# q and k projections as float32r products of split operands, one root in the second preparation, and another order of the jobs

## The chip, the core and the metric

The kernel runs on one core of one Trainium2 chip, as one program. The metric is device time in microseconds (us) of that core. A core has TensorE (PE: matmuls; its weight loads are listed as PEld), VectorE (DVE), ScalarE (ACT), GpSimd (POOL) and SyncE (SP, which here only issues DMAs). Matmuls write to PSUM, which has eight banks of 128 x 512 float32; VectorE and ScalarE read it, GpSimd can't.

## The reference, cut to what matters

```python
x = x + L0_xattn(layernorm(x), ctx, ...)   # 16 heads, rotary
x = x + L0_ffn(layernorm(x), ...)          # 8 attention experts, gated top 2
x = x + L1_xattn(layernorm(x), ctx, ...)   # layernorms x again, with pre_g, pre_b; 8 heads
x = x + L1_ffn(layernorm(x), ...)          # three layers of +1/-1 weights
# L0_ffn, for each of the 8 experts:
q = x @ qw.T + qb; k = x @ kw.T + kb; v = x @ vw.T + vb      # 256 wide, 16 heads of 16
o = softmax(q k^T / 4) v
acc = acc + (o @ ow.T + ob) * gate
```

x is 4 sequences of 512 tokens of 256. Every expert is computed for every token; a router gives the gates. L1_xattn normalises its input, which is already a layernorm of x, once more: (x - m) / sqrt(v + eps), twice.

## The kernel before, in words

The stages run one after the other, each in a block that ends when all engines are through: `prepare_stage` (line 112), which layernorms and transposes x and the context; the first context attention; `layernorm_stage` (line 258); `expert_stage` (line 853); `prepare_stage` again; the second context attention; `sign_stage` (line 1417), the last, whose matmuls have float32r operands, an exact high part and the rest of a number (line 1462).

**The expert stage** works through 32 pairs of an expert and a sequence (pair m: expert m // 4, sequence m % 4). Per pair:

- `project`, four jobs (q and k, each in two halves of 128 features). A job is four float32 matmuls of 256 tokens into the shared PSUM bank SH (line 1111); a float32 matmul is two records in the trace, so a job has eight. ScalarE adds the bias (`project_taken`, line 1183), GpSimd makes the high part and the rest (`project_high`, line 1343; `split_low`, line 1350), and SyncE moves them into the layout by heads (`move_split`, twelve DMAs, line 939).
- `maxima`, 32 jobs: two scores matmuls that use half of the rows of the array each (line 1061); VectorE takes the largest of each row (line 1221). `max_split` (lines 1232, 1234), `row_max` (a transpose on TensorE, line 1099), `max_taken` (ScalarE) and `move_max` (SyncE) put the split maxima beside q, as two further rows.
- `attend`, 32 jobs: the transposed scores with the maxima taken off (line 1075); ScalarE takes the exponential (line 1174).
- `values`, 16 jobs: four products side by side in the array (line 1091). `evacuate`, `move_out`, `invert`, `keep` and `spread` carry sums and results over ScalarE, SyncE, VectorE and DMAs to `norm` on GpSimd (lines 1374, 1381), which starts with the output bias times the gates (lines 1360, 1365, once per pair).
- `project_v` (line 1123) and `add` (line 1138), two jobs each; VectorE adds the products to x.

`maxima` and `attend` share three slots of two PSUM banks in turn; `project`, `project_v`, `add` and `row_max` share the single bank SH, each after the evacuation of the one before.

**The order** is a list written out, `PLAN` (line 699): one round of steps, each with an offset that says which pair it works on in that round. Every engine runs through the same list and executes its own steps in that order, waiting on semaphores; only the order on each engine counts, and the offsets of different engines may differ by whole rounds. `round_steps` (line 757) puts the router's steps in and moves the first pairs' projections. TensorE's steps of one round are, with m maxima, a attend, V values, P a piece of project, Q of project_v, A of add, T row_max:

```
mVamVamVmaaVmaAAAmamAVmaVamaVmTamVamaPPPPamaVmaPPPPamaVamVamaVQmamQQQammTaVmamQQQQmaVmamAAAAmaaVVammPPPPmamPPamPPa
```

Weights are loaded ahead: `ExpertWeights.load_first` (line 847) in the layernorm stage, later ones by `load_qk` (line 982), which waits until ScalarE has taken the fourth projection of an expert's last pair, and in `move_out`. All of the output biases (1 MB) come with the first `move_max`.

**The second preparation** is `prepare_stage` with rounds == 2: VectorE normalises x, takes the moments of the result, ScalarE four further roots, VectorE normalises again; TensorE transposes, and ScalarE evacuates with pre_g and pre_b as scale and bias (line 231). The context is done between.

## Time and profile before

| | us |
|---|---|
| median of three runs (lowest, highest) | 2286.74 (2281.0, 2287.39) |
| the profiled execution | 2284.45 |
| its span, first to last instruction | 2282.7 |
| busy: PE, DVE, ACT, POOL | 2153.9, 1620.6, 1434.8, 682.1 |
| first matmul of the expert stage, first of the second attention | 174.77, 1992.22 |

The span is cut by what runs in it: first attention to about 165, experts to 1966, second preparation to 1992, second attention and the last stage to the end. In a group's row the number behind the bar is busy time, then the mean of one in ns, then the idle time of the engine just before them, and what ended it. A matmul's recorded end is modelled, and matmuls overlap, so what a job takes is read from its start to the start of the next.

### The profile page before, as it was taken

The numbers are of one execution on the slowest core, as the hardware profiler recorded it, in microseconds if no ns is written. First come the engines' busy times: TensorE is split into PE (matmuls) and PEld (weight loads), VectorE is DVE, ScalarE is ACT, GpSimd is POOL, SyncE is SP. The second block draws the span as 40 slices with busy tenths as digits, with TensorE's granted clock in tenths as the row PEclk, the third lists the DMA queues.
The fourth block names the chain that finished last, engine by engine and source line by source line (L and its number), as shares of the span: only waits on it lengthen the run. The fifth ranks groups of instructions, "written<-read, shape, count | busy, mean of one in ns | idle before, by whom it ended". The sixth has DMA issues, their size and how long they took to land. (4 is left out here: it accounts for less than half of the span.)

```text
span 2282.7 us, 33574 instructions
## 1 busy us (share of the span) xinstructions
PE 2153.9 (94%) x12708; PEld 1142.7 (50%) x12708; DVE 1620.6 (71%) x2073; ACT 1434.8 (63%) x1766; POOL 682.1 (30%) x606
## 2 busy tenths in 40 slices
PE   6988899999999999999999999999999999397999
PEld 3676444444444444444444444444444433265887
DVE  5657777777777777777777777777777773575432
ACT  2432467777776777777777777777777768245542
POOL 2312033333333343333333333333333332022000
PEclk9989799999999999999999999999999989698999
DMA  2003122222222222222222223222222220100000
GB/s 72 1 19 108 55 92 87 77 79 96 89 90 82 99 77 78 89 92 91 88 98 77 79 77 109 88 84 80 96 79 83 81 73 27 68 1 1 10 10 19
DMA packets 99833, 159.82 MB, mean 70 GB/s; under 512 B 27464, under 2 KB 27848, under 8 KB 99144
## 3 DMA queue, kind: packets, MB, share of 16 engines
q1 hardware_dynamic: 99672, 157.67, 20.2%
q8 instruction: 101, 1.65, 0.3%
q14 instruction: 60, 0.49, 0.1%
HBM read 33.74 MB, written 3.15 MB: 16 GB/s over the span
## 5 line engine op out<-in xcount | busy, mean ns | idle before, releaser
L1221 DVE TENSOR_REDUCE experts_nmx<-ps 128x2 f32<-128x1024 f32 x1024 | 1228.9, 1223 | 373.2 <-PE ps L1061 373.1
L1174 ACT ACTIVATE experts_prob<-ps 128x1024 f32<-128x1024 f32 x1024 | 1020.1, 1024 | 363.1 <-PE ps L1075 359.4
L1091 PE MATMUL ps<-experts_prob,experts_vs 128*32 128x512 f32 x4096 | 543.7, 609 | 2.0 <-ACT experts_out_sb L1210 1.0
L1061 PE MATMUL ps<-experts_ks,experts_qs 48*128 48x512 f32 x2048 | 446.3, 443 | 12.2 <-DVE experts_nmx L1221 9.1
L1075 PE MATMUL ps<-experts_qs,experts_ks 50*128 50x512 f32 x2048 | 445.9, 443 | 11.1 <-DVE experts_nmx L1221 5.5
L1075 PEld LDWEIGHTS ps<-experts_qs,experts_ks 50*128 50x128 f32 x2048 | 193.1, 186 | 293.5 <-issue 169.7
L1061 PEld LDWEIGHTS ps<-experts_ks,experts_qs 48*128 48x128 f32 x2048 | 194.9, 187 | 274.9 <-issue 120.6
L1350 POOL TENSOR_TENSOR experts_parts<-experts_raw,experts_parts 128x512 fp32r<-128x512 f32 x128 | 163.5, 1279 | 525.1 <-PE ps L1075 525.1
L1111 PE MATMUL ps<-main_xnT,expert_weights_wqk 128*128 128x256 f32 x1024 | 266.5, 399 | 4.4 <-ACT experts_raw L1183 2.9
L1111 PEld LDWEIGHTS ps<-main_xnT,expert_weights_wqk 128*128 128x128 f32 x1024 | 183.5, 191 | 77.5 <-issue 42.9
L1374 POOL TENSOR_TENSOR experts_nd<-experts_nd 128x512 f32<-128x512 f32 x64 | 81.8, 1278 | 351.6 <-DMA experts_nd<-kept 341.1
L1091 PEld LDWEIGHTS ps<-experts_prob,experts_vs 128*32 128x32 f32 x4096 | 84.4, 108 | 188.7 <-issue 174.5
L1343 POOL CAST experts_parts<-experts_raw 128x512 fp32r<-128x512 f32 x128 | 75.1, 614 | 327.2 <-DMA experts_ks<-experts_parts 278.0
L1138 PE MATMUL ps<-expert_weights_wo,experts_onT 128*128 128x256 f32 x512 | 139.5, 406 | 14.0 <-POOL experts_onT L1381 13.0
L1123 PE MATMUL ps<-expert_weights_wv,main_xnT 128*128 128x256 f32 x512 | 137.8, 403 | 0.0
L1183 ACT ACTIVATE experts_raw<-ps,expert_weights_wqk 128x512 f32<-128x512 f32 x128 | 87.6, 684 | 65.2 <-PE ps L1111 61.8
L1462 PE MATMUL ps<-sign_hp,main_w 128*128 128x512 f32 x512 | 123.0, 393 | 0.0
L1138 PEld LDWEIGHTS ps<-expert_weights_wo,experts_onT 128*128 128x128 f32 x512 | 91.6, 194 | 58.3 <-issue 47.4
L1123 PEld LDWEIGHTS ps<-expert_weights_wv,main_xnT 128*128 128x128 f32 x512 | 90.4, 191 | 58.0 <-issue 48.9
L1360 POOL TENSOR_SCALAR experts_gated<-experts_ob,main_gates 128x256 f32<-128x256 f32 x128 | 116.1, 922 | 0.1
L1597 DVE TENSOR_TENSOR sign_hp<-main_xnT,sign_hp 128x512 fp32r<-128x512 f32 x64 | 44.3, 692 | 96.9 <-ACT sign_hp L1558 96.9
L1462 PEld LDWEIGHTS ps<-sign_hp,main_w 128*128 128x128 f32 x512 | 96.0, 188 | 21.1
(174 smaller groups left out, 1633.1 us busy)
## 6 DMA issues: line engine op xcount, KB each, us to landing
experts_qs<-experts_parts SPq DMA_DIRECT2D x384, 128.0 KB, 2.8
experts_ks<-experts_parts SPq DMA_DIRECT2D x384, 128.0 KB, 2.8
experts_nd<-experts_out_sb SPq DMA_DIRECT2D x128, 128.0 KB
experts_nd<-kept SPq DMA_DIRECT2D x128, 128.0 KB
expert_weights_wqk<-in_e_qk SPq DMA_DIRECT2D x8, 514.0 KB, 4.1
experts_qs<-experts_nm SPq DMA_DIRECT2D x256, 8.0 KB
main_x<-in_x SPq DMA_DIRECT2D x4, 512.0 KB, 6.7
expert_weights_wv<-in_e_v SPq DMA_DIRECT2D x8, 256.0 KB, 4.2
```

The lines of the kernel that those rows point to most:

```text
L1061: last = nc.tensor.matmul(pair_of("maxima", m, a)[:, j, :], qs[m % 2][rows, slot, q * P:(q + 1) * P], ks[m % 2][rows, slot, :], start=True ...
L1075: last = nc.tensor.matmul(pair_of("attend", m, a)[:, j, :], ks[m % 2][rows, 2 * g + p, k * P:(k + 1) * P], qs[m % 2][rows, 2 * g + p, :], ...
L1091: last = nc.tensor.matmul(OUT[32 * j:32 * (j + 1), :], vs[m % 2][:, k, G4 * g + j, :, :].rearrange("p d a -> p (d a)"), prob[:, k, j, :], ...
L1111: last = nc.tensor.matmul(SH[:, half * n:(half + 1) * n], wqk[:, col:col + P], t.xnT[:, kc, tok:tok + n], start=kc == 0, stop=kc == KC - 1)
L1123: last = nc.tensor.matmul(SH[:, tile * D:(tile + 1) * D], t.xnT[:, kc, tok:tok + P], wv[m // B % 2][:, kc * D:(kc + 1) * D], start=kc == 0 ...
L1138: last = nc.tensor.matmul(SH[:, tile * D:(tile + 1) * D], onT[:, kc, q * P:(q + 1) * P], wo[m // B % 2][:, kc * D:(kc + 1) * D], start=kc ...
L1174: nc.scalar.activation(prob[:, k, 2 * p:2 * p + 2, :], pair_of("attend", m, a), ACT.Exp, scale=DH ** -0.5)\
L1183: nc.scalar.activation(raw[:, a % 2, :], SH, ACT.Identity, bias=bias).then_inc(raw_ready, 1)
L1221: nc.vector.tensor_reduce(nmx[:, q, :, slot], pair_of("maxima", m, a), AX.X, ALU.max, negate=True)\
L1350: nc.gpsimd.tensor_tensor(parts[:, a % 2, 1, :], raw[:, a % 2, :], parts[:, a % 2, 0, :].bitcast(F32), ALU.subtract)\
L1360: last = nc.gpsimd.tensor_scalar(gated[:, k, :], ob[:, m // B, :], t.gates[:, m // B, m % B * TB + k:m % B * TB + k + 1], None, ALU.mult)
L1462: last = nc.tensor.matmul(target, w[:, k, c * P:(c + 1) * P], src[:, part, k, :], start=k == 0 and part == 0, stop=k == n - 1 and part == 1)
```

## The change

- A `project` job becomes six matmuls with float32r operands of 512 tokens: high weights by high x, high weights by the rest of x, the rest of the weights by high x, two chunks of 128 each. It comes in three pieces.
- The operands are split by GpSimd: a pair's tokens in `split_x`, an expert's weights in `split_w` (a cast and a subtraction each). Both wait until TensorE has done the fourth projection of the pair before. The first weights and the first sequence are split in the layernorm stage, the sequence by ScalarE (cast) and VectorE (subtraction).
- Raw q and k weights go into the buffer `gated`, which is also that of the bias products (`biases`) and of the router's scratch (`choice`); `load_qk` waits for an earlier pair's bias (`biased`) where it waited for `raw_ready`. Projection biases have a buffer and a load of their own; output biases are loaded expert by expert, seven of the eight loads in `move_out`.
- The second preparation has a function of its own. One root, of v (1 + eps) + eps^2, takes the place of two layernorms in a row; VectorE evacuates half of the transposed tiles, and the mask, which that attention does not use, is not loaded.
- `PLAN` is another list. TensorE's steps of one round, in the same letters, with the pair offsets of `project` now 3 and 4:

```
maaVmaVmamTamVmamPPPamVamaVamVammAAAAamVamQQQQaamVVmamVamPamPPammQQQQmamAAAAammVaVamaVaTmaVmamPPPmaaPPPamaVamV
```

In it the jobs 2, 3, 0 and 1 of `project` follow in this order; the third run of P is the second part of job 3, the fourth is job 0 of the next pair. GpSimd's order in a round is, with the pair relative to one p: high and low of job 0 of p, norm 0 of p - 3, high and low of job 1 of p, norm 1 of p - 3, split_x of p + 1, high and low of job 2 of p, split_w if p is an expert's last pair, high and low of job 3 of p. SyncE's `load_qk` of p stands behind `move_split` of the first half of p and ahead of a `move_out`.

The diff, cut to its core:

```diff
+def prepare_again(nc, t, io, name, ahead):
...
+        @block.scalar
+        def _(act):
+
+            nc.scalar.activation(t.std[:], t.x_mv[:, :, 1], ACT.Sqrt, bias=t.eps2, scale=1 + EPS).then_inc(std_ready, 1)
+            act.wait_ge(c_var, 1)
+            nc.scalar.activation(c_dev[:, 0, :], c_mv[:, :, 1], ACT.Sqrt, bias=t.eps).then_inc(c_std, 1)
+            act.wait_ge(pre_in, 16)
+            for b in range(B):
+                act.wait_ge(turned, b + 1)
+                nc.scalar.activation(t.xnT[:, 0, b * S:(b + 1) * S], x_bank(b, 0), ACT.Identity, bias=t.pre[:, 1, 0:1],
+                                     scale=t.pre[:, 0, 0:1])
+                if b == 0:
+                    for c in range(KC):
+                        act.wait_ge(c_turned, c + 1)
+                        src = t.ps[:, c, 0:NCTX]
+                        nc.scalar.copy(t.ctxT[:, c, :], src).then_inc(c_kept, 1)
+                        act.wait_ge(c_kept, c + 1)
+                        kept = t.ctxT[:, c, :].rearrange("p (b k) -> p b k", b=B)
+                        nc.scalar.copy(t.ctxT2[:, c, :, :, :], bcast(kept, 2, 2)).then_inc(c_taken, 1)
+                if b == 1:
+                    for c in range(KC):
+                        act.wait_ge(c_turned, KC + c + 1)
+                        nc.scalar.activation(t.ctxnT[:, c, :], t.ps[:, KC + c, 0:NCTX], ACT.Identity,
+                                             bias=t.pre[:, 1, c:c + 1], scale=t.pre[:, 0, c:c + 1]).then_inc(c_taken, 1)
...
+            def kept(b):
+
+                dve.wait_ge(turned, b + 1)
+                nc.vector.tensor_scalar(t.xnT[:, 1, b * S:(b + 1) * S], x_bank(b, 1), t.pre[:, 0, 1:2], t.pre[:, 1, 1:2],
+                                        ALU.mult, ALU.add)
+
+            dve.wait_ge(std_ready, 1)
+            steps.did(nc.vector.reciprocal(t.rstd[:], t.std[:]))
+            steps.wait()
+            for b in range(2):
+                normalise(nc, t, b, xn, t.x, t.x_mv).then_inc(xn_ready, 1)
+            dve.wait_ge(ctx_in, 16)
+            for i in range(NCTX // P):
+                steps.did(nc.vector.bn_stats(c_stats[:, i, :], cx[:, i, :]))
+            steps.wait()
+            for i in range(NCTX // P):
+                last = nc.vector.bn_aggr(c_mv[:, i, :], c_stats[:, i, :])
+            last.then_inc(c_var, 1)
+            normalise(nc, t, 2, xn, t.x, t.x_mv).then_inc(xn_ready, 1)
+            dve.wait_ge(c_std, 1)
+            steps.did(nc.vector.reciprocal(c_dev[:, 1, :], c_dev[:, 0, :]))
+            steps.wait()
+            for i in range(NCTX // P):
+                last = nc.vector.tensor_scalar(cn[:, i, :], cx[:, i, :], c_mv[:, i, 0:1], c_dev[:, 1, i:i + 1],
+                                               ALU.subtract, ALU.mult)
+            last.then_inc(c_normed, 1)
+            normalise(nc, t, 3, xn, t.x, t.x_mv).then_inc(xn_ready, 1)
+            dve.wait_ge(pre_in, 16)
+            for b in range(B):
+                kept(b)
...
+            turn_x(0)
+            pe.wait_ge(ctx_in, 16)
+            turn_ctx(0, cx)
+            turn_x(1)
+            pe.wait_ge(c_normed, 1)
+            turn_ctx(1, cn)
+            for b in range(2, B):
+
+                pe.wait_ge(c_taken, KC * (b - 1))
+                turn_x(b)
...
+        @block.gpsimd
+        def _(pool):
+            weights.split(nc, pool, 0)
...
+            dve.wait_ge(kept, 1)
+            dve.wait_ge(weights.xh_made, 1)
+            nc.vector.tensor_tensor(weights.xl[:], t.xnT[:, :, 0:S], weights.xh[:].bitcast(F32), ALU.subtract)\
+                .then_inc(weights.x_split, 1)
...
+                if b == 0:
+                    last.then_inc(kept, 1)
+                    nc.scalar.copy(weights.xh[:], t.ps[:, 0:KC, :]).then_inc(weights.xh_made, 1)
...
-FIRST_AFTER = {("maxima", 0, 2): ("project", 1, 0), ("maxima", 0, 5): ("project", 1, 1),
-               ("maxima", 0, 8): ("project_v", 0, 0), ("maxima", 0, 10): ("project_v", 0, 1)}
+FIRST_AFTER = {("project_taken", 0, 3): [("values_taken", 0, 0), ("values_taken", 0, 1)],
+               ("project", 0, 3, 2): [("project_v", 0, 0), ("project_v", 0, 1)],
+               ("maxima", 0, 4): [("project", 1, 0), ("project_taken", 1, 0)],
+               ("maxima", 0, 6): [("project", 1, 1), ("project_taken", 1, 1)]}
...
     def load_first(self, sp):
-        for buffer, src, semaphore in ((self.wqk, self.io["e_qk"][0], self.wqk_in), (self.wv[0], self.io["e_v"][0], self.wv_in),
-                                       (self.wo[0], self.io["e_o"][0], self.wo_in), (self.vb, self.io["e_vb"], self.vb_in)):
-            sp.dma_start(buffer[:], src).then_inc(semaphore, 16)
+        for buffer, src, semaphore in ((self.gated[:], self.io["e_qk"][0], self.wqk_in),
+                                       (self.wv[0][:], self.io["e_v"][0], self.wv_in),
+                                       (self.wo[0][:], self.io["e_o"][0], self.wo_in),
+                                       (self.qkb[:], self.io["e_qkb"], self.b_in), (self.vb[:], self.io["e_vb"], self.b_in)):
+            sp.dma_start(buffer, src).then_inc(semaphore, 16)
+
+    def split(self, nc, pool, e):
+
+        raw = self.gated[:]
+        pool.wait_ge(self.wqk_in, 16 * (e + 1))
+        nc.gpsimd.tensor_copy(self.w_high[:], raw).then_inc(self.wh_made, 1)
+        pool.wait_ge(self.wh_made, e + 1)
+        nc.gpsimd.tensor_tensor(self.w_low[:], raw, self.w_high[:].bitcast(F32), ALU.subtract).then_inc(self.w_split, 1)
...
+                        r.wait(biased, lambda m: m + 1, m - 2)
+                    load(wv[(m // B + 1) % 2][:], io["e_v"][m // B + 1], wv_in)
+                    load(wo[(m // B + 1) % 2][:], io["e_o"][m // B + 1], wo_in)
+                    load(ob[:, (m // B + 1) % 2, :], io["ob"][:, m // B + 1, :], ob_in)
...
-                    r.wait(raw_ready, project_count, m, 3)
-                    load(wqk, io["e_qk"][m // B + 1], wqk_in)
+                    r.wait(biased, lambda m: BIASED_BEFORE[m] + 1, m)
+                    load(gated[:], io["e_qk"][m // B + 1], wqk_in)
...
-                (c, w), (half, kc) = divmod(a, 2), divmod(i, 2)
+                c, w = divmod(a, 2)
                 if i == 0:
                     shared(r, "project", m, a)
-                    if m % B == 0 and a == 0:
-                        r.wait(wqk_in, lambda m: 16 * (m // B + 1), m)
-                col = ((w * KC + c) * KC + kc) * P
-                tok, n = (m % B) * S + half * S // 2, S // 2
-                last = nc.tensor.matmul(SH[:, half * n:(half + 1) * n], wqk[:, col:col + P], t.xnT[:, kc, tok:tok + n],
-                                        start=kc == 0, stop=kc == KC - 1)
-                if i == PIECES - 1:
+                    if a == 0:
+                        r.wait(x_split, lambda m: m + 1, m)
+                        if m % B == 0:
+                            r.wait(w_split, lambda m: m // B + 1, m)
+                weights, x = ((w_high, xh), (w_high, xl), (w_low, xh))[i]
+                for kc in range(KC):
+                    col = ((w * KC + c) * KC + kc) * P
+                    last = nc.tensor.matmul(SH, weights[:, col:col + P], x[:, kc, :], start=i == 0 and kc == 0,
+                                            stop=i == 2 and kc == KC - 1)
+                if i == PIECES["project"] - 1:
...
+            def split_x(r, m, _):
+                if m == 0:
+                    return
+
+                r.wait(misc_made, misc_count, m - 1, "project", 3)
+                x = t.xnT[:, :, (m % B) * S:(m % B + 1) * S]
+                nc.gpsimd.tensor_copy(xh[:], x).then_inc(xh_made, 1)
+                r.wait(xh_made, lambda m: m + 1, m)
+                nc.gpsimd.tensor_tensor(xl[:], x, xh[:].bitcast(F32), ALU.subtract).then_inc(x_split, 1)
+
+            def split_w(r, m, _):
+                if m % B == B - 1 and m < PAIRS - 1:
+                    r.wait(misc_made, misc_count, m, "project", 3)
+                    weights.split(nc, pool, m // B + 1)
```

## Rows read from the trace of the kernel before

**Rows 1.** Stretches: busy us (count) of PE, PEld, DVE, ACT, POOL; clock, DMA share, GB/s
```profile
360.00:1798.00 1438.00, 1435.04 (x8856) 669.81 (x8856) 1124.36 (x1134) 1034.16 (x1188) 512.72 (x459) 1.00 0.26 87
```

**Rows 2.** Timeline of GpSimd: start and length in us; first and last of 28
```profile
359.94 2.40 POOL L1365 TENSOR_TENSOR main_x<-main_x,experts_gated 128x1024 f32<-128x1024 f32 x1
...
1798.21 2.41 POOL L1365 TENSOR_TENSOR main_x<-main_x,experts_gated 128x1024 f32<-128x1024 f32 x1
```

**Rows 3.** Groups by line, 360 to 1798 us, VectorE, ScalarE, GpSimd
```profile
L1221 DVE TENSOR_REDUCE experts_nmx<-ps 128x2 f32<-128x1024 f32 x864 | 1037.9, 1223 | 310.9 <-PE ps L1061 310.9
...
L1174 ACT ACTIVATE experts_prob<-ps 128x1024 f32<-128x1024 f32 x864 | 861.7, 1023 | 304.7 <-PE ps L1075 301.7
...
L1350 POOL TENSOR_TENSOR experts_parts<-experts_raw,experts_parts 128x512 fp32r<-128x512 f32 x108 | 138.2, 1279 | 453.7 <-PE ps L1075 453.7
...
L1365 POOL TENSOR_TENSOR main_x<-main_x,experts_gated 128x1024 f32<-128x1024 f32 x27 | 64.9, 2405 | 2.3
L1343 POOL CAST experts_parts<-experts_raw 128x512 fp32r<-128x512 f32 x108 | 63.1, 612 | 200.9 <-DMA experts_ks<-experts_parts 200.9
```

**Rows 4.** Timeline of TensorE, 1044 to 1056 us
```profile
1044.86 1.99 PE L1111 MATMUL ps<-main_xnT,expert_weights_wqk 128*128 128x256 f32 x8
1046.78 0.50 PE L1075 MATMUL ps<-experts_qs,experts_ks 50*128 50x512 f32 x2
1047.12 0.39 PE L1061 MATMUL ps<-experts_ks,experts_qs 48*128 48x512 f32 x2
1047.36 0.39 PE L1075 MATMUL ps<-experts_qs,experts_ks 50*128 50x512 f32 x2
1047.67 1.06 PE L1091 MATMUL ps<-experts_prob,experts_vs 128*32 128x512 f32 x8
1048.67 0.50 PE L1075 MATMUL ps<-experts_qs,experts_ks 50*128 50x512 f32 x2
...
1052.23 0.70 PE L1123 MATMUL ps<-expert_weights_wv,main_xnT 128*128 128x256 f32 x2
1052.86 0.50 PE L1061 MATMUL ps<-experts_ks,experts_qs 48*128 48x512 f32 x2
```

**Rows 5.** Timeline of TensorE in the last stage
```profile
2139.78 3.37 PE L1462 MATMUL ps<-sign_hp,main_w 128*128 128x512 f32 x14
2142.98 1.08 PE L1462 MATMUL ps<-sign_xp,main_w 128*128 128x512 f32 x4
```

**Rows 6.** Groups by line, 360 to 1798 us, TensorE
```profile
L1099 PE MATMUL ps<-main_const,experts_nms 128*16 128x128 f32 x216 | 32.6, 274 | 0.0
```

**Rows 7.** DMA issues: count, KB each, median us to landing
```profile
expert_weights_wqk<-in_e_qk SPq DMA_DIRECT2D x8, 514.0 KB, 4.1
```

**Rows 8.** Timeline of SyncE and TensorE, 164 to 180 us
```profile
164.78 0.33 SPq L850 DMA_DIRECT2D expert_weights_wqk<-in_e_qk  x1
...
174.77 1.97 PE L1111 MATMUL ps<-main_xnT,expert_weights_wqk 128*128 128x256 f32 x8 [1.07 <-PEq L260]
```

**Rows 9.** Groups by line, 1966.1 to 1993 us, VectorE
```profile
L107 DVE TENSOR_SCALAR prepare_xn<-prepare_xn,main_mv,main_rstd 128x256 f32<-128x256 f32 x16 | 5.5, 408 | 0.1
...
L176 DVE BATCH_NORM_STATS2 main_stats<-prepare_xn 128x6 f32<-128x256 f32 x16 | 5.5, 406 | 0.0
L179 DVE BATCH_NORM_AGGREGATE main_mv<-main_stats 128x2 f32<-128x6 f32 x16 | 1.5, 157 | 0.1
L150 DVE RECIPROCAL main_rstd<-main_std 128x4 f32<-128x4 f32 x8 | 1.3, 168 | 1.9 <-ACT main_std L199 1.9
```

**Rows 10.** One line of VectorE: ns min/median/max, first and last start
```profile
L490 DVE TENSOR_SCALAR attn_attend_prob<-ps x16: 656/685/692, 2014.4 to 2048.2; 128x512 f32<-128x512 f32 x16
```

**Rows 11.** One line of VectorE: ns min/median/max, first and last start
```profile
L1232 DVE CAST experts_nms<-experts_nmx x64: 169/178/467, 225.8 to 1905.7; 128x32 fp32r<-128x32 f32 x64
```

**Rows 12.** Timeline of GpSimd and VectorE, 1102 to 1107 us
```profile
1102.38 3.63 POOL L1360 TENSOR_SCALAR experts_gated<-experts_ob,main_gates 128x256 f32<-128x256 f32 x4
...
1105.59 0.46 DVE L1232 CAST experts_nms<-experts_nmx 128x32 fp32r<-128x32 f32 x1
```

260 lines of the change are left out of this document (146 added, 114 removed).

## The prediction

> **What bounds the kernel now.** I looked first at where the time lies. From 360 to 1798 us, 63% of the span, the expert stage runs in a steady state: TensorE is busy 1435.04 of 1438 us at a granted clock of 1.00 (2.4 GHz), VectorE and ScalarE about three quarters, GpSimd a third [rows 1]. The reader is to see that only one engine has no idle time. The once-per-pair addition of the output bias on GpSimd starts at 359.94 and, 27 pairs later, at 1798.21: 53.27 us a pair [rows 2]. The idle time of the others fits: VectorE's maxima and ScalarE's exponentials wait 310.9 and 301.7 us for TensorE's scores [rows 3].
>
> Busy time overstates TensorE, since its matmuls overlap, so I read start to start. A whole q or k projection, eight records of 256 columns, goes from 1044.86 to the next job at 1046.78, 1.92 us; a run of two records takes 0.63 us (1052.23 to 1052.86) [rows 4]. Six records more cost 1.29 us, 0.215 us each, and a fixed 0.20 us comes with every run of such full-array matmuls. The half-array jobs (maxima, attend) follow each other after 0.34, 0.24 and 0.31 us, 0.30 in the mean, and a values job takes 1.0 us [rows 4]. So TensorE's time per pair is its work in order plus 0.2 us for each change of kind, and a microsecond taken from it is one taken from the period, as long as nothing it waits for is late.
>
> **The change, part by part.** *Projections.* A job becomes six float32r matmuls of 512 columns. The same shape and type, 128 rows by 512 columns, goes in the last stage 14 records in 3.20 us (2139.78 to 2142.98), 0.229 us each, weight loads hidden [rows 5]. A job then takes 0.20 + 6 x 0.229 = 1.57 us, 0.35 less than 1.92; four jobs 1.4 us a pair. Bounds: at 0.215 each (the float32 records) the saving is 1.7, at 0.235 it is 1.24. I take 0.229, the row of the same shape.
>
> *Order.* I counted full-array runs per pair in both lists. The projections have five in both; add and project_v go from three each to two each. Two runs fewer save 2 x 0.2 = 0.4 us (nothing, if the freed time is lost to waits; that is the low end). Maxima, attend, values and row_max keep their numbers and neighbours (38 adjacent pairs of half-array jobs in both lists). Together 1.8 us a pair: 53.27 becomes 51.5. I count 29 periods, the 27 of the steady stretch and one at each end: 29 x 1.8 = 52 us; between 29 x 1.24 = 36 and 29 x 2.1 = 61.
>
> *GpSimd's new work.* Each pair's tokens are split (cast 128x1024, subtraction 128x1024), and once per expert its weights (both at 128x2048). From 0.612 us per cast of 512 columns and 2.405 us for a two-input operation of 1024 [rows 3] that is 1.2 + 2.4 = 3.6 us a pair and 2.4 + 4.8 = 7.2 us an expert. GpSimd idles long enough (it waits 453.7 and 200.9 us in the steady stretch [rows 3]), so I cost it at nothing; its cover is a deadline. Both splits wait until TensorE has finished the fourth projection of the pair before, and the next pair's first projection must have them. In the new list TensorE does between those 19 half-array jobs (5.7 us), four values jobs (4.0), an add and a project_v (3.84) and a row_max (32.6 us over 54, 0.6 [rows 6]): 14.1 us. GpSimd needs 3.6 us for the tokens, and at an expert's end also a project_high and split_low queued between (0.61 + 1.28) and 7.2 us for the weights, 12.7 us and some 0.5 of hand-overs. That is ahead by 10 us for most pairs and by under 1 us at the seven changes of expert. No instruction of 2048 columns is shown; its cost lies between 2.4 us (the 1024 row) and 5.1 (four of 512 at 1.28).
>
> *Waits and transfers moved.* SyncE's weight load now waits for the output bias of an earlier pair, because raw weights, bias products and router scratch share one buffer. Behind it stand the moves out of the next result and the maxima's moves. That bias is reached in GpSimd's queue before the half split that the preceding SyncE step needs, so the wait should be over when SyncE comes to it. The load took 4.1 us to land [rows 7]; it is issued about half a period before the weights are wanted. SyncE issues seven more loads (the bias rows per expert) and one for the q and k biases, each a fraction of a microsecond on a queue that is off the path: nothing.
>
> *Start of the expert stage.* Its first matmul is at 174.77, ten us after the weights were asked for at 164.78 [rows 8]. They land at about 169.2 [rows 7, 8]; GpSimd's 7.2 us end at 176.6, and VectorE's new subtraction of 1024 columns (about 1.2 us, as the reduction [rows 3]) may come after it. The stage starts 2 to 3.5 us later, less 2 x 0.35 for the first two projections: +2.2 us. The fill and the drain are ordered anew; I found no step that gets longer and take 0, with 5 us either way.
>
> *Second preparation.* VectorE is its chain. It loses the second normalisation (5.5 us), its statistics (5.5 and 1.5), seven of eight reciprocals (1.1) [rows 9] and the mask; it gains four evacuations of 0.685 us [rows 10], of which two stand behind the last normalisation, where ScalarE's evacuations stood. With about 1 us for that longer end I get -12.6 us, between -9 (ScalarE, which copies the context in between, ends last) and -14.
>
> The sum stands against the profiled execution, 2284.45 us (span 2282.7; the median of the three runs is 2.3 us above it): 2284.45 - 52 - 12.6 + 2.2 = 2222 us.
>
> **A rule against it.** The longest GpSimd instruction doubles, to 4.8 us. VectorE's cast that splits the maxima takes 169 ns at the least and 467 at the most [rows 11]; the long one at 1105.59 ends at 1106.05, when the fourth of GpSimd's multiplications of 0.9 us, begun at 1102.38, has just ended at 1106.01 [rows 12]. The Trainium skill ("SBUF — State Buffer", Who interferes with whom) says that a VectorE copy or cast in a two-port mode, or an operation with two SBUF inputs, waits for the whole of a GpSimd instruction that has the shared pair, while a reduction never does. The trace agrees: the reductions hold 1223 ns [rows 3], the cast does not hold its 169. By that rule a cast that meets the weights' split would wait up to 4.8 us.
>
> **The rivals.**
> 1. *Weights late.* Against 14.1 us GpSimd has 13.2; with a slower 2048-column form, or a held VectorE, it is late at the seven changes of expert. At 2 to 4 us each, 14 to 28 us: about 2243. For it: the margin of 0.9 us. Against: only seven times.
> 2. *The new order loses what TensorE gains.* Score jobs share three PSUM slots, and a shorter period makes waits for VectorE (1223 ns a slot) show. If all of the stage's gain goes, 2284.45 - 12.6 + 2.2 = 2274. For it: every idle row of TensorE names those two engines. Against: they idle a quarter of the period.
> 3. *Casts held each pair (the other side).* Two casts a pair; each may meet an instruction of 2.4 us, of which it waits 2.2 at most. If TensorE stands for all of it, 2 x 2.2 x 30 = 132 us, 2354; for half, 2288. It decides from 2.1 us of standing a pair (62 us over 30), and then the kernel is slower. For it: the 467 ns. Against: today's held cast costs 0.3 us without idling TensorE, and GpSimd is idle in half of the period. The skill's rule above is this one.
> 4. *The change doesn't do what it says.* If the float32r weight loads are not hidden, each matmul takes the 0.34 us of an exposed half-array job: 0.2 + 6 x 0.34 = 2.24 us, 0.32 more than now. 29 x (1.28 - 0.4) = +25 us, minus 10: about 2300. Against: the last stage hides them [rows 5].
>
> **How the numbers follow.** My forecast has 0.70, weights late 0.14, the order 0.06, held casts 0.07, exposed loads 0.03. The forecast's own range is 2206 (-61, -14, -4, +1) to 2248 (-36, -9, +4, +5); rival 1 ends at 2250, so I give 2206 to 2250, which leaves out rivals 2 to 4. A measurement of this kernel tells 0.3% (7 us) from no change. Faster: the forecast, rivals 1 and 2, 0.90. Within 0.3%: 0.03 of the held casts. Slower: 0.04 of them and rival 4, 0.07.
>
> **What would show it.** Right: the bias additions 51.5 us apart; a whole projection 1.57 us from its start to the next job; the second preparation about 12 us shorter; TensorE's first expert matmul 2 to 3 us later. Wrong: TensorE waiting at its first projection of an expert for GpSimd's subtraction (rival 1); more waits of score jobs for VectorE (2); the cast's mean in microseconds (3); projection records 0.34 us apart (4).

## The result and the profile after

The changed kernel takes 2248.98 us in the median (2247.67 to 2251.3), the kernel before 2287.06 us on the same chip: the ratio is 0.9837, with a 95% interval of 0.9821 to 0.9853. The change gains 37 us. The forecast was 2222 us with a range of 2206 to 2250: the sign and the places are right, and the size is a little more than half of what was said. The profiled execution took 2247.67 us (span 2245.9), against 2284.45 before.

To find where the 36.8 us between the two profiled executions lie, I cut both traces at the same events: VectorE's first reduction of maxima of a pair (an expert and a sequence), the end of the expert stage, the first matmul of the second attention. In us from the start of the span:

| from, to | before | after | difference |
|---|---|---|---|
| start to the first of the layer norm's 16 normalisations | 166.71 | 166.35 | -0.4 |
| to TensorE's first expert matmul | 8.06 | 11.12 | +3.1 |
| to the first reduction of maxima (195.48, 203.62) | 20.71 | 26.15 | +5.4 |
| two periods of filling, to the third pair's first reduction (307.59, 318.88) | 112.11 | 115.26 | +3.2 |
| 29 steady periods, to the last pair's (1850.32, 1825.56) | 1542.73 | 1506.68 | -36.1 |
| to the end of the expert stage (1966.68, 1942.12) | 116.36 | 116.56 | +0.2 |
| second preparation (to 1992.22, 1954.39) | 25.54 | 12.27 | -13.3 |
| to the end of the span | 290.48 | 291.51 | +1.0 |

The sum is -36.8 us. Two lines carry the gain and three lines, all at the start of the expert stage, give 11.7 us back. Not all of them are equally firm. A run below, prepare_alone, has the kernel before up to its second preparation, so it times the same lines once more: 20.71 us again to the first reduction and 53.19 us a steady period against 53.20, but 115.98 us for the two periods of filling. The +3.2 us of that line is within what one and the same code varies by.

**The steady stage.** First its engines, in the view by windows (the stretch, its length, then busy time and instructions of TensorE, its weight loads, VectorE, ScalarE, GpSimd, then granted clock, DMA share, GB/s); it answers to [rows 1]:

```profile
360.00:1820.00 1460.00, 1448.05 (x8984) 658.92 (x8982) 1178.07 (x1180) 1079.09 (x1238) 646.12 (x542) 1.00 0.27 89
```

TensorE is busy for 1448 of 1460 us and still the bound. But it now lacks 12 us, where it lacked 3. GpSimd has gone from 512.72 us in 1438 to 646.12 in 1460: the splits. The period can be read from GpSimd's once-per-pair token subtraction, the fifth and the last of 31 (the bias addition of [rows 2] no longer comes at even distances):

```profile
400.59 2.36 POOL L1481 TENSOR_TENSOR expert_weights_xl<-main_xnT,expert_weights_xh 128x1024 fp32r<-128x1024 f32 x1
...
1751.47 2.36 POOL L1481 TENSOR_TENSOR expert_weights_xl<-main_xnT,expert_weights_xh 128x1024 fp32r<-128x1024 f32 x1
```

(1751.47 - 400.59) / 26 = 51.96 us a pair, where the forecast had 51.5 and the kernel before had 53.27 [rows 2]. The timeline of TensorE shows both what came as said and what was missing; it answers to [rows 4]:

```profile
1100.23 0.50 PE L1193 MATMUL ps<-experts_ks,experts_qs 48*128 48x512 f32 x2
1100.57 0.40 PE L1207 MATMUL ps<-experts_qs,experts_ks 50*128 50x512 f32 x2
1100.80 0.40 PE L1193 MATMUL ps<-experts_ks,experts_qs 48*128 48x512 f32 x2
1101.13 0.60 PE L1231 MATMUL ps<-main_const,experts_nms 128*16 128x128 f32 x4
1102.05 0.50 PE L1207 MATMUL ps<-experts_qs,experts_ks 50*128 50x512 f32 x2 [0.32 <-DVE experts_nmx L1358]
...
1104.74 0.73 PE L1246 MATMUL ps<-expert_weights_xh,expert_weights_w_high 128*128 128x512 f32 x2
1105.31 0.62 PE L1246 MATMUL ps<-expert_weights_xl,expert_weights_w_high 128*128 128x512 f32 x2
1105.78 0.63 PE L1246 MATMUL ps<-expert_weights_xh,expert_weights_w_low 128*128 128x512 f32 x2
1106.34 0.50 PE L1207 MATMUL ps<-experts_qs,experts_ks 50*128 50x512 f32 x2
```

A projection goes from 1104.74 to the next job at 1106.34: 1.60 us, forecast 1.57, before 1.92. And the attend job at 1102.05 waited 0.32 us for VectorE. Its PSUM slot is that of the maxima job at 1100.23, whose reduction ends 1.77 us after that job starts; what stands between takes less. The view of TensorE's waits (us in total, times, longest) shows this wait in every pair, 28 times from 360 to 1815 us. After, and then the kernel before over its steady stretch:

```profile
PE ps L1207 <- DVE experts_nmx L1358: 9.0, 28, 0.3
PE ps L1193 <- DVE experts_nmx L1358: 0.7, 4, 0.2
```

```profile
PE ps L1111 <- ACT experts_raw L1183: 0.5, 1, 0.5
```

VectorE's groups, answering to [rows 3], give the second thing, which before was there only in part; the last line is that of the cast before, from 360 to 1798 us:

```profile
L1358 DVE TENSOR_REDUCE experts_nmx<-ps 128x2 f32<-128x1024 f32 x900 | 1075.7, 1222 | 280.7 <-PE ps L1193 276.5
...
L1369 DVE CAST experts_nms<-experts_nmx 128x32 fp32r<-128x32 f32 x56 | 23.7, 422 | 0.0
L1371 DVE TENSOR_TENSOR experts_nms<-experts_nmx,experts_nms 128x32 f32<-128x32 f32 x56 | 20.2, 360 | 1.9
```

```profile
L1232 DVE CAST experts_nms<-experts_nmx 128x32 fp32r<-128x32 f32 x54 | 16.7, 309 | 0.9
```

The cast and the subtraction that split the maxima take 422 and 360 ns in the mean; before they took 309 and 192. The reductions are what they were, 1222 ns.

**The second preparation**, lines of SyncE, VectorE, ScalarE and TensorE, from the timeline after; then its first and last line before:

```profile
1942.12 0.34 SPq L253 DMA_DIRECT2D prepare_cx<-in_ctx  x1
...
1943.77 0.25 DVE L294 RECIPROCAL main_rstd<-main_std 128x16 f32<-128x16 f32 x1 [1.91 <-ACT main_std L261]
...
1950.99 3.10 DVE L290 TENSOR_SCALAR main_xnT<-ps,second_pre 128x512 f32<-128x512 f32 x4
...
1953.28 0.78 ACT L267 ACTIVATE main_xnT<-ps,second_pre 128x512 f32<-128x512 f32 x1 [0.52 <-PE ps L324]
1954.39 1.97 PE L442 MATMUL ps<-second_w,second_ctxT 128*128 128x256 f32 x8 [1.15 <-PEq L237]
```

```profile
1966.68 0.35 SPq L136 DMA_DIRECT2D prepare_cx<-in_ctx  x1
...
1992.22 1.97 PE L342 MATMUL ps<-second_w,second_ctxT 128*128 128x256 f32 x8 [1.67 <-PEq L118]
```

25.5 us have become 12.3: x has one reciprocal and one normalisation, and VectorE's and ScalarE's last evacuations end together (1954.09 and 1954.06).

**The start of the expert stage.** One line of the timeline before, then the timeline after:

```profile
166.71 5.26 DVE L107 TENSOR_SCALAR ln_xn<-main_x,main_x_mv,main_rstd 128x256 f32<-128x256 f32 x16
```

```profile
166.35 8.12 DVE L107 TENSOR_SCALAR ln_xn<-main_x,main_x_mv,main_rstd 128x256 f32<-128x256 f32 x16
...
167.95 1.04 POOL L973 CAST expert_weights_w_high<-expert_weights_gated 128x1024 fp32r<-128x1024 f32 x1 [37.79 <-DMA expert_weights_gated<-in_e_qk]
...
169.06 2.34 POOL L975 TENSOR_TENSOR expert_weights_w_low<-expert_weights_gated,expert_weights_w_high 128x1024 fp32r<-128x1024 f32 x1
...
171.94 4.33 PE L393 MATMUL ps<-main_const,ln_xn 128*128 128x128 f32 x24 [2.18 <-DVE ln_xn L107]
...
194.90 4.30 DVE L1417 TENSOR_SCALAR experts_prob<-experts_prob,main_mv,main_rstd 128x128 f32<-128x128 f32 x4
...
195.04 1.10 POOL L1479 CAST expert_weights_xh<-main_xnT 128x1024 fp32r<-128x1024 f32 x1 [10.72 <-PE ps L1246]
...
196.22 2.35 POOL L1481 TENSOR_TENSOR expert_weights_xl<-main_xnT,expert_weights_xh 128x1024 fp32r<-128x1024 f32 x1
```

Here VectorE's work stretches wherever GpSimd's new splits stand beside it. Sixteen normalisations of the layer norm take 8.12 us (5.26 before), and the router's last four take 4.30 us, where four of its others take 1.1. TensorE's transposes, and behind them ScalarE's copies, wait for the held normalisations: 2.18 us at 171.94. The weights are 1024 columns, not the 2048 that I counted: 1.04 and 2.34 us.

### The profile page after: what moved, and what is told of

It reads as the page before. It is cut to its first block and busy times, and to the rows that moved or that the text cites. A ratio compares the mean times of both kernels' runs of the same rounds, so it can differ in the third digit from the quotient of the medians.

```text
span 2245.9 us, 33123 instructions
## 1 busy us (share of the span) xinstructions
PE 2112.8 (94%) x12452; PEld 1104.5 (49%) x12452; DVE 1626.7 (72%) x2021; ACT 1433.9 (64%) x1754; POOL 816.9 (36%) x684
## 3 DMA queue, kind: packets, MB, share of 16 engines
q1 hardware_dynamic: 100680, 157.64, 20.7%
## 5 line engine op out<-in xcount | busy, mean ns | idle before, releaser
L1207 PE MATMUL ps<-experts_qs,experts_ks 50*128 50x512 f32 x2048 | 451.3, 453 | 19.4 <-DVE experts_nmx L1358 15.7
L1193 PE MATMUL ps<-experts_ks,experts_qs 48*128 48x512 f32 x2048 | 439.9, 440 | 18.4 <-DVE experts_nmx L1358 15.2
L1273 PE MATMUL ps<-expert_weights_wo,experts_onT 128*128 128x256 f32 x512 | 130.8, 399 | 14.9 <-POOL experts_onT L1534 13.9
L1258 PE MATMUL ps<-expert_weights_wv,main_xnT 128*128 128x256 f32 x512 | 128.2, 393 | 1.5 <-ACT experts_raw L1320 0.8
L1320 ACT ACTIVATE experts_raw<-ps,expert_weights_qkb 128x512 f32<-128x512 f32 x128 | 87.8, 686 | 60.3 <-PE ps L1246 60.3
L1513 POOL TENSOR_SCALAR expert_weights_gated<-experts_ob,main_gates 128x256 f32<-128x256 f32 x128 | 116.4, 928 | 0.1
L1258 PEld LDWEIGHTS ps<-expert_weights_wv,main_xnT 128*128 128x128 f32 x512 | 92.2, 190 | 35.2 <-ACT experts_raw L1320 12.3
L1534 POOL TENSOR_SCALAR experts_onT<-experts_nd,expert_weights_vb 128x512 f32<-128x512 f32 x64 | 100.3, 1567 | 10.7 <-POOL experts_nd L1527 5.3
L1246 PE MATMUL ps<-expert_weights_xh,expert_weights_w_high 128*128 128x512 f32 x256 | 95.5, 455 | 5.1 <-ACT experts_raw L1320 3.9
```

Of the source, the lines that this page charges most:

```text
L1193: last = nc.tensor.matmul(pair_of("maxima", m, a)[:, j, :], qs[m % 2][rows, slot, q * P:(q + 1) * P], ks[m % 2][rows, slot, :], start=True ...
L1207: last = nc.tensor.matmul(pair_of("attend", m, a)[:, j, :], ks[m % 2][rows, 2 * g + p, k * P:(k + 1) * P], qs[m % 2][rows, 2 * g + p, :], ...
L1246: last = nc.tensor.matmul(SH, weights[:, col:col + P], x[:, kc, :], start=i == 0 and kc == 0, stop=i == 2 and kc == KC - 1)
L1258: last = nc.tensor.matmul(SH[:, tile * D:(tile + 1) * D], t.xnT[:, kc, tok:tok + P], wv[m // B % 2][:, kc * D:(kc + 1) * D], start=kc == 0 ...
L1273: last = nc.tensor.matmul(SH[:, tile * D:(tile + 1) * D], onT[:, kc, q * P:(q + 1) * P], wo[m // B % 2][:, kc * D:(kc + 1) * D], start=kc ...
L1513: last = nc.gpsimd.tensor_scalar(biases[:, k, :], ob[:, m // B % 2, :], t.gates[:, m // B, m % B * TB + k:m % B * TB + k + 1], None, ALU.mult)
```

## The experiments

The theory after the result: the terms of the prediction were right one by one, and three waits that were costed at nothing make up the difference: slot waits for VectorE in the new list, VectorE's operations held by GpSimd's casts, and a start that is held up in a row. Periods below are read as above, fifth to last token subtraction. Ratios are to the kernel before on the same chip. In experiments 4, 5, 8, 9 and 10 the interval overlaps that of the changed kernel (0.9821 to 0.9853): there the whole time tells no difference from it, and what is read is the trace. The rivals were that the products bring less than said, that the list brings nothing, or that GpSimd's new work itself costs the 0.5 us a pair.

**1. The products alone undone** (old_products).

```diff
-weights, x = ((w_high, xh), (w_high, xl), (w_low, xh))[i]
-for kc in range(KC):
+tok, n = (m % B) * S, S // 2
+for j in ((0,), (1,), (2, 3))[i]:
+    half, kc = divmod(j, 2)
     col = ((w * KC + c) * KC + kc) * P
-    last = nc.tensor.matmul(SH, weights[:, col:col + P], x[:, kc, :], start=i == 0 and kc == 0,
-                            stop=i == 2 and kc == KC - 1)
+    last = nc.tensor.matmul(SH[:, half * n:(half + 1) * n], w_high[:, col:col + P].bitcast(F32),
+                            t.xnT[:, kc, tok + half * n:tok + (half + 1) * n],
+                            start=kc == 0, stop=kc == KC - 1)
```

> The changed kernel with the projections' products put back to float32 (eight records of 256 columns a job, from the high half of the weights alone and the unsplit tokens; the low halves are made and not used). Theory: the job takes 1.92 us again instead of 1.59, four of them 1.35 us a pair: 53.3 us a pair, 2288 to 2294 us, a little slower than the kernel before less its second preparation. Rival (the list carries the gain): 52.0 to 52.6 us a pair, 2250 to 2270 us.

Measured: 2294.27 us, ratio 1.0028 (1.0015 to 1.0041); 53.33 us a pair (407.43 to 1794.09). The theory holds: 53.33 - 51.96 = 1.38 us a pair, against the 1.4 of the prediction. Without the float32r products the rest of the change, with the splits still made, is no gain at all.

**2. The list alone undone** (old_order), with the splits put into it by me, and the order of the fill with it.

```diff
-    ("maxima", 2, 0), ("attend", 1, 1), ("attend", 1, 2), ("values", 0, 14), ("max_split", 1, 1),
...
+    ("split_low", 0, 0), ("split_low", 0, 1), ("move_max", -1, 1), ("spread", -2, 1),
+    ("maxima", 1, 15), ("values", 0, 4), ("attend", 0, 15),
...
+    ("maxima", 1, 18), ("project_taken", 2, 3), ("attend", 0, 17), ("split_x", 1, 0), ("split_w", 0, 0),
+    ("project_high", 0, 2), ("attend", 0, 18), ("values", 0, 7),
...
```

> The changed kernel with the list of jobs of the kernel before (its projections in three pieces, the split of the tokens and of the weights put on GpSimd ahead of the third half split of the pair before, fill as before); float32r projections, early weights and the new second preparation stay. Theory (the products carry the steady gain; the new list saves two full-array runs a pair, 0.4 us, and gives as much back in waits of score jobs): 51.9 us a pair as in the changed kernel (51.95), the time from the layer norm's end to the first maximum some 5 us shorter, the whole 2238 to 2248 us. Rival (the new list earns its 0.4 us): 52.3 to 52.5 us a pair, 2255 to 2262 us.

Measured: 2261.64 us, ratio 0.9884 (0.9867 to 0.99); 52.55 us a pair (402.16 to 1768.45). My theory fell and the rival holds: the new list is worth 0.59 us a pair against this one. The start-to-start time of the add and project_v jobs accounts for 0.40 of it (2 x 4.05 us a pair here, 2 x 3.85 in the changed kernel: the two fewer runs of full-array matmuls). The rest, 0.19 us, fits where I put the splits, as two lines say, one of the groups and one of the waits, 360 to 1820 us:

```profile
L1365 DVE CAST experts_nms<-experts_nmx 128x32 fp32r<-128x32 f32 x55 | 51.0, 928 | 1.0
```

```profile
PE ps L1242 <- POOL expert_weights_w_low L971: 5.2, 5, 2.3
```

The maxima's cast takes 928 ns in the mean, since every second one meets GpSimd's token subtraction and takes 1.4 us; and the first projection of an expert waits up to 2.3 us for the weights, 5.2 us in 28 pairs or 0.19 each. So both of my rivals 1 and 3 exist as mechanisms. The changed kernel's list avoids the first (no such wait is in its trace) and has the second in part. The start did not come out as I had expected either: from the first normalisation to the first reduction it takes 36.4 us, where the changed kernel takes 37.3, so 0.8 us less and not 5.

**3. The second preparation alone** (prepare_alone): the kernel before with the new function.

```diff
-            prepare_stage(nc, t, io, "prepare1", [], None, [(W, io["a1"], W_in)] + [
+            prepare_again(nc, t, io, "prepare1", [(W, io["a1"], W_in)] + [
...
-                          (t.pre[:, 0, :], t.pre[:, 1, :]), 2)
```

> The kernel before with the new second preparation alone. Theory: 13 us less, all of it between the end of the expert stage and the first matmul of the second attention (25.5 us becomes 12 to 13): 2272 to 2276 us. Rival (the freed time is stood again later, where the attention waits for its weights): under 8 us less, 2279 us or more.

Measured: 2274.83 us, ratio 0.9943 (0.9928 to 0.9958), 12.0 us less on the medians. From the load of the context to the second attention's first matmul it takes 12.3 us (1969.92 to 1982.19), as in the changed kernel. This part stands alone and adds to the others.

**4. GpSimd's token split cut down** (small_split).

```diff
-nc.gpsimd.tensor_copy(xh[:], x).then_inc(xh_made, 1)
+nc.gpsimd.tensor_copy(xh[:, :, 0:16], x[:, :, 0:16]).then_inc(xh_made, 1)
...
-nc.gpsimd.tensor_tensor(xl[:], x, xh[:].bitcast(F32), ALU.subtract).then_inc(x_split, 1)
+nc.gpsimd.tensor_tensor(xl[:, :, 0:16], x[:, :, 0:16], xh[:, :, 0:16].bitcast(F32), ALU.subtract).then_inc(x_split, 1)
```

> The changed kernel with GpSimd's split of each pair's tokens cut to 16 of 512 columns (the other columns keep the first pair's halves, so the products are not the reference's); the waits stay. Theory (the split lies in GpSimd's idle time; what holds VectorE's cast and subtraction of the maxima are the casts of the projections' halves): no change, 51.9 us a pair, cast and subtraction of the maxima 0.42 and 0.36 us in the mean as now, 2247 to 2250 us. Rival (GpSimd's new work is what costs the missing 0.5 us a pair): 51.5 us a pair, 2234 to 2240 us.

Measured: 2246.08 us, ratio 0.9824 (0.98 to 0.9848); 52.04 us a pair (395.55 to 1748.47). The steady stage is no faster, so the 3.4 us of GpSimd's new work per pair are hidden there, as the prediction had it. The groups of this run (360 to 1820 us) show the maxima's split still held, by other instructions than the one cut down:

```profile
L1481 POOL TENSOR_TENSOR expert_weights_xl<-main_xnT,expert_weights_xh 128x32 fp32r<-128x32 f32 x27 | 6.8, 253 | 2.3
```

```profile
L1369 DVE CAST experts_nms<-experts_nmx 128x32 fp32r<-128x32 f32 x56 | 24.3, 434 | 0.0
```

**5. The maxima's split freed of GpSimd's casts** (casts_free).

```diff
 r.wait(raw_ready, project_count, m, a)
+if a == 2 and m >= 1:
+    r.wait(max_split, row_count, m - 1, 0)
```

> The changed kernel in which GpSimd starts the third half split of a pair only when VectorE has split the first half of the maxima of the pair before, so that no GpSimd cast runs beside that split. Theory (GpSimd's casts hold VectorE's cast and subtraction; TensorE stands for a part of it): VectorE's cast and subtraction take 0.17 and 0.19 us in every case (now 0.42 and 0.36 in the mean), and the step of a score job behind them (0.43 us in the mean, up to 0.67) falls to 0.33: 0.1 us a pair, 3 us less, 2245 to 2247 us. Rival of my prediction (held casts cost TensorE most of what VectorE loses): 0.4 us a pair or more, 2237 us or less.

Measured: 2245.41 us, ratio 0.9818 (0.98 to 0.9837); 51.84 us a pair (402.79 to 1750.76). Groups of this run, 360 to 1820 us, and waits, 360 to 1815 us:

```profile
L1371 DVE TENSOR_TENSOR experts_nms<-experts_nmx,experts_nms 128x32 f32<-128x32 f32 x56 | 10.8, 192 | 1.9
L1369 DVE CAST experts_nms<-experts_nmx 128x32 fp32r<-128x32 f32 x56 | 9.7, 172 | 0.0
```

```profile
PE ps L1207 <- DVE experts_nmx L1358: 9.1, 28, 0.3
```

The casts take 172 and the subtractions 192 ns now, which shows what held them. VectorE gets back 2 x (250 + 168) ns = 0.84 us a pair, and TensorE 0.11: of a held cast TensorE stands an eighth, not half or all. That is little, but clear: the six other profiles with this steady list have periods from 51.96 to 52.04, and the two with freed casts 51.84 and 51.82 (combined, below). The main wait, 0.32 us a pair, is untouched: it has nothing to do with GpSimd.

**6 and 7. Two attempts on the slot wait** (values_first, turn_ahead): a values job, or nothing but the transposition, moved in TensorE's list.

```diff
-    ("maxima", 2, 3), ("max_taken", 1, 1), ("row_max", 1, 1), ("project_high", -4, 3), ("attend", 1, 5),
-    ("maxima", 2, 4), ("spread", -2, 0), ("split_low", -4, 3), ("values", 1, 0),
+    ("maxima", 2, 3), ("max_taken", 1, 1), ("row_max", 1, 1), ("project_high", -4, 3), ("values", 1, 0),
+    ("attend", 1, 5), ("maxima", 2, 4), ("spread", -2, 0), ("split_low", -4, 3),
```

```diff
-    ("maxima", 2, 2), ("attend", 1, 4),
-    ("maxima", 2, 3), ("max_taken", 1, 1), ("row_max", 1, 1), ("project_high", -4, 3), ("attend", 1, 5),
+    ("maxima", 2, 2), ("row_max", 1, 1), ("attend", 1, 4),
+    ("maxima", 2, 3), ("max_taken", 1, 1), ("project_high", -4, 3), ("attend", 1, 5),
```

> The changed kernel with one values job a pair moved ahead of the attend job that follows the first transposition of the maxima. Theory (that attend job waits 0.3 us a pair for VectorE to free its slot; a values job needs no slot): the step from the transposition to the next job falls from 0.59 to about 0.3 us, the period from 51.95 to 51.65, 30 times 0.3 = 9 us less, 2238 to 2242 us. Rival (the wait moves to the next score job): 51.9 us a pair, 2247 to 2250 us.

> The changed kernel with the first transposition of a pair's maxima one job earlier, ahead of the attend job that stands before it (other engines' lists unchanged). Theory (the 0.3 us a pair is the time from the maxima job whose slot is wanted to the end of its reduction, 1.77 us, which nothing between fills; the order of what stands between changes it by the 0.2 us of a change of array form at most): the wait falls from 0.32 to about 0.1 us, the period to 51.75, 6 us less, 2241 to 2245 us. Rival (as with the values job, the wait turns up at ScalarE's slots): period 51.95 or more, 2248 us or more.

Measured: 2259.76 us, ratio 0.9881 (0.9865 to 0.9897), 52.35 us a pair (402.12 to 1763.33); and 2265.81 us, ratio 0.9906 (0.9891 to 0.9921), 52.37 us a pair (403.92 to 1765.59). Both are slower, and the mechanism of the rival holds in both, at a higher price in values_first than the rival had. The waits, 360 to 1820 us, of the one and of the other:

```profile
PE ps L1207 <- ACT experts_prob L1309: 16.6, 28, 0.6
```

```profile
PE ps L1193 <- ACT experts_prob L1309: 8.9, 28, 0.3
```

The wait for VectorE is gone, and in its place the next score job waits for ScalarE's exponential to free its slot. With three slots, reductions of 1.22 us and exponentials of 1.02, each of the three arrangements tried has a wait of 0.3 us or more at this place. Each of the two loses 0.4 us a pair against the changed kernel, and the timelines show that the loss lies in the moved place itself. From the transposition to the projection behind it, in values_first:

```profile
1107.65 0.60 PE L1231 MATMUL ps<-main_const,experts_nms 128*16 128x128 f32 x4
...
1111.66 0.74 PE L1246 MATMUL ps<-expert_weights_xh,expert_weights_w_high 128*128 128x512 f32 x2
```

From the maxima job ahead of it to the same projection, in turn_ahead:

```profile
1108.72 0.49 PE L1193 MATMUL ps<-experts_ks,experts_qs 48*128 48x512 f32 x2
...
1113.68 0.73 PE L1246 MATMUL ps<-expert_weights_xh,expert_weights_w_high 128*128 128x512 f32 x2
```

That is 4.01 us, where the changed kernel takes 3.61 (1101.13 to 1104.74), and 4.96, where it takes 4.51 (1100.23 to 1104.74). The waits shown make up only a part of it: in values_first they grow from 0.35 to 0.60 us a pair, in turn_ahead they don't grow at all. The rest stands in longer steps from one score job to the next there, and what sets those the runs don't tell.

**8. The first weights' split held back** (hold_first).

```diff
 def _(pool):
+    pool.wait_ge(xn_ready, B)
     weights.split(nc, pool, 0)
```

> The changed kernel in which GpSimd's split of the first expert's weights waits until VectorE's sixteen normalisations are done. Theory (the split holds VectorE's operations by the port that they share): the sixteen take 5.2 to 5.3 us instead of 8.1, VectorE's subtraction ends 2.8 us earlier, GpSimd's ends at about 175.1 and sets the end of the stage: first expert matmul 0 to 1 us earlier, the whole 0 to 1 us less. Rival (the normalisations are slow for another reason, as their own data): still 8.1 us, first expert matmul 3 us later.

Measured: 2249.96 us, ratio 0.9835 (0.9817 to 0.9853). One line of VectorE (ns min/median/max, first and last start), and the timeline:

```profile
L107 DVE TENSOR_SCALAR ln_xn<-main_x,main_x_mv,main_rstd x16: 405/407/412, 166.0 to 170.9; 128x256 f32<-128x256 f32 x16
```

```profile
171.21 1.22 DVE L374 TENSOR_TENSOR expert_weights_xl<-main_xnT,expert_weights_xh 128x1024 fp32r<-128x1024 f32 x1
171.36 1.96 POOL L974 CAST expert_weights_w_high<-expert_weights_gated 128x1024 fp32r<-128x1024 f32 x1 [41.53 <-DVE ln_xn L107]
173.40 2.34 POOL L976 TENSOR_TENSOR expert_weights_w_low<-expert_weights_gated,expert_weights_w_high 128x1024 fp32r<-128x1024 f32 x1
...
176.24 0.70 PE L1247 MATMUL ps<-expert_weights_xh,expert_weights_w_high 128*128 128x512 f32 x2 [3.36 <-PEq L349]
```

The sixteen normalisations take 5.26 us again: GpSimd's split is what stretched them. Now the order is the other way round and so is the victim: VectorE's subtraction began first, at 171.21, and GpSimd's cast takes 1.96 us instead of 1.04. The first expert matmul comes 10.2 us after the first normalisation instead of 11.1, and the first reduction at 203.70 all the same: it waits for something later.

**9 and 10. The first maxima** (v_back, route_free).

```diff
-FIRST_AFTER = {("project_taken", 0, 3): [("values_taken", 0, 0), ("values_taken", 0, 1)],
-               ("project", 0, 3, 2): [("project_v", 0, 0), ("project_v", 0, 1)],
+FIRST_AFTER = {("project_taken", 1, 2): [("project_v", 0, 0), ("values_taken", 0, 0)],
+               ("maxima", 0, 10): [("project_v", 0, 1), ("values_taken", 0, 1)],
```

route_free is the same, and in GpSimd's split of tokens:

```diff
 r.wait(misc_made, misc_count, m - 1, "project", 3)
+if m == 1:
+    pool.wait_ge(r_normed, B)
 x = t.xnT[:, :, (m % B) * S:(m % B + 1) * S]
```

> The changed kernel with the first pair's two project_v jobs and their evacuations put back behind the maxima (after the third projection of the second pair is evacuated, and behind maxima 10); all else as changed. Theory (in TensorE's order they now stand before route_turn and the first maxima, each waiting for an evacuation): the first reduction of the maxima 5 us earlier (198.5 instead of 203.6), the whole 3 to 6 us less, 2243 to 2246 us. Rival (the time is only stood later in the fill): first reduction earlier, second pair's maxima where they are now (318.9), 2248 to 2250 us.

> As v_back, and GpSimd's first split of tokens (of the second pair) waits until VectorE has normalised the router's hidden rows. Theory (in v_back the path to the first maxima runs through those normalisations, 16 of 0.34 us, of which four took 1.1, 2.5, 0.6 and 1.4 us beside GpSimd's split): all sixteen take 0.34 us, the first reduction comes 31 to 33 us after the first normalisation of the stage before (36.1 in v_back, 37.3 in the changed kernel, 28.8 before), the whole 2245 to 2249 us (v_back 2252). Rival (the fill is set elsewhere, its start only moves a wait): the first reduction at 31 to 33, the third pair's where it is in v_back, 2250 to 2253 us.

Measured: v_back 2252.02 us, ratio 0.9851 (0.9831 to 0.9872), first reduction 36.1 us after the first normalisation; route_free 2248.38 us, ratio 0.983 (0.9816 to 0.9844), first reduction 32.1 us after it. In v_back the two project_v jobs are out of the way, and the path shows what else was in it (timeline, VectorE and TensorE):

```profile
195.93 5.45 DVE L1417 TENSOR_SCALAR experts_prob<-experts_prob,main_mv,main_rstd 128x128 f32<-128x128 f32 x4
```

```profile
201.52 1.08 PE L1162 MATMUL ps<-main_const,experts_prob 128*128 128x128 f32 x4 [3.27 <-DVE experts_prob L1417]
```

With GpSimd held back, in route_free, all sixteen take 0.34 us:

```profile
L1417 DVE TENSOR_SCALAR experts_prob<-experts_prob,main_mv,main_rstd x16: 340/341/346, 191.7 to 196.2; 128x128 f32<-128x128 f32 x16
```

So my first theory of the start, the two jobs alone, fell: the jobs and the held normalisations lay side by side, and taking away one shows the other. From TensorE's first expert matmul to the first reduction, v_back has 24.9 us; small_split, whose short split holds the normalisations less, has 24.9 too; the changed kernel has 26.2, and route_free, with both away, 20.9, where the kernel before had 20.7. What the 4 to 5 us of an earlier start are worth by themselves can't be told from this run. The third pair's first reduction comes 152.2 us after the first normalisation; the changed kernel has 152.5 in one profile and 156.7 in another (changed_again, below), and the kernel before 140.9, or 144.8 in prepare_alone.

**11 and 12. Both together, beside the changed kernel on one chip** (combined is casts_free, route_free and hold_first).

> The changed kernel as it is, beside the combination on the same chip: 2247 to 2251 us, ratio to the kernel before 0.983 to 0.985; period 51.95 us.

> casts_free, route_free and hold_first together. Theory (in the steady stage only the freed casts are worth something, 0.12 us a pair; an earlier start is stood again in the fill, at a lower granted clock): period 51.83 us, 2243 to 2247 us, 2 to 5 us under the changed kernel. Rival (the starts add up now that none of them is held): 2240 us or less.

Measured: changed_again 2252.64 us, ratio 0.9848 (0.9833 to 0.9862); combined 2239.8 us, ratio 0.9795 (0.978 to 0.9811). The intervals are apart: the combination beats both kernels, 12.8 us under the changed one on the medians. I had expected 2 to 5; the rival holds. (changed_again itself came out 1.6 us above the top of what I had said for it.) In the two profiles the first reduction comes 30.6 instead of 38.9 us after the first normalisation, the third pair's 149.4 instead of 156.7, and 29 periods are 6 us shorter (51.81 against 52.02 each; by the token subtractions 51.82 against 51.96, or 4 us). But the fill differs between executions of one kernel, too: the two profiles of the changed kernel have 152.5 and 156.7 for that stretch. So the gain is measured as a whole, and its division into some 7 us of start and 4 to 6 of steady stage comes from one pair of profiles.

## Why the prediction was right, and where it failed

**The range: held by luck.** The mechanisms of the gain were right, but 2248.98 us lies 1 us inside a range that ends at 2250 only because rival 1 did, and rival 1 did not happen. The forecast's own range ended at 2248; the profiled execution, 2247.67, is just inside it, and the same kernel in another set of runs (changed_again, 2252.64) is outside both. Against the profiled execution the forecast was 25.6 us too low.

**Projections: right.** 0.35 us a job was said; 1.92 - 1.60 = 0.32 is in the timeline, and undoing the products costs 1.38 us a pair, where 1.4 was said. Rival 4 (weight loads in the open) is out.

**Order: the gain is there, and a loss that I set at zero.** Two fewer runs were said to save 0.4 us a pair; add and project_v together, start to start, fall from 8.09 to 7.70 us a pair. The step that failed is "TensorE's time per pair is its work in order ..., as long as nothing it waits for is late": I took the neighbours of the score jobs as equal in both lists and did not ask of each score job which slot it takes over and what stands between. The waits are 9.7 us in 28 pairs, 0.35 us a pair, and held casts cost 0.11. 1.8 - 0.46 = 1.34 us a pair, against 53.27 - 51.96 = 1.31 measured in the steady stretch; over 29 periods, 36.1 us in place of 52, that is 16 of the 25.6 us. It is rival 2 at a quarter of its strength: not "the gain lost", but one place in the list where three slots are too few. (That "every idle row of TensorE names those two engines" was no argument for it: the steady stretch before has one such row, the 0.5 us shown above, and it names ScalarE at a projection.)

**GpSimd's new work: right that it is hidden, wrong in the working.** The weights' split is 3.4 us, not 7.2, because the buffer has 1024 columns, as the 514 KB of its load in [rows 7] could have told (128 rows of 1028 float32, biases included); so the deadline had nearly 4 us more of margin than I gave it. No wait of a projection for the weights is in the trace, and rival 1 did not happen here. With the old list it did, at 5.2 us in all.

**Held casts (rival 3): real, and cheap in the steady stage.** What was held per pair is 0.84 us on VectorE, of which TensorE stood 0.11. The prediction's bound, all or half of it, was far too high. VectorE waits 280.7 us for scores in that stretch, which leaves room to take up most of the delay. Where it was dear I did not look: at the start, where VectorE is on the path. The rule of the Trainium skill ("SBUF — State Buffer", Who interferes with whom) that I held against the change says that whoever issues first has the shared pair for its whole instruction. The rows agree in both directions: VectorE's normalisations stretch from 0.40 to 2.5 us beside GpSimd's subtraction, and in hold_first GpSimd's cast stretches from 1.04 to 1.96 beside VectorE's subtraction. I applied the rule to the casts only, and it concerns the normalisations as well.

**Start and fill: the failed term.** The first matmul was said to come 2 to 3.5 us later, and it came 2.7 later (174.77 to 177.47), but from mistaken parts: the split is half as long as I took it, and what made it late was VectorE being held. "I found no step that gets longer and take 0" for the fill is wrong by 5.4 us up to the first reduction, where its bound was 5: two project_v jobs ahead of the first maxima, and router normalisations held by the split of the second pair's tokens; with both away it is 20.9 or 20.4 us (route_free, combined) against 20.7 before. The 3.2 us of the two filling periods behind it are not clear of what they vary by: 112.1 and 116.0 us with the fill of the kernel before, 115.3 and 117.8 in the two profiles of the changed kernel. A lower clock goes with them. The clock is in the windows from 175 to 320 us, before and after:

```profile
175.00:320.00 145.00, 126.83 (x666) 69.99 (x665) 110.48 (x165) 63.53 (x80) 29.25 (x30) 0.88 0.24 82
```

```profile
175.00:320.00 145.00, 120.39 (x571) 64.19 (x569) 104.68 (x155) 55.93 (x72) 32.56 (x30) 0.79 0.19 64
```

```profile
192.06 1.21 PE L1246 MATMUL ps<-expert_weights_xh,expert_weights_w_high 128*128 128x512 f32 x2 [1.96 <-ACT experts_raw L1320]
```

The granted clock, a mean over its two levels of 1.2 and 2.4 GHz, is 0.79 in place of 0.88 and TensorE has idled 6.4 us more. At 192.06, right after TensorE stood 1.96 us waiting for ScalarE, three pairs of float32r matmuls take 1.21, 1.06 and 1.06 us, where they take 0.73, 0.62 and 0.63 in the timeline of the steady stage above; the granted clock of 192 to 195 us is 0.52, that of the 7 us before it 1.00. That the held start brought the lower level is not shown: combined, whose start is not held, still has 0.80 in this stretch and 118.8 us for the two filling periods.

**Drain and second preparation: right.** 0 and -12.6 were said; +0.2 and -13.3 are there, and the function alone brings 12.0. The sum, redone with what was measured (the start's 11.7 less the 0.4 us of the table's first line), is 2284.45 - 36.1 - 13.3 + 11.3 + 0.2 + 1.0 = 2247.6 us.

## What to carry to other kernels

When TensorE is the bound, its work in order gives the gain, but each job that takes over a buffer needs its own line: which job had it, when the reader is done, and what stands between. One place too tight costs its wait in every period, and in both attempts here moving a job only handed the wait to the next buffer. An engine that is idle on average can still be on the path in the start: work put on GpSimd was free here only where VectorE was not at that moment what everyone waited for. And before a few microseconds of a fill are explained, the same code is best timed twice.
